# Attention and FFN over 32 sequences: inputs laid out turned, FFN passes placed by chunk, weight unpacking in the first iteration

### Which function is being tuned?

```python
x = x + xattn(layernorm(x), ctx, ctx, Wq, Wk, Wv, Wo, bo, g)
x = x + einsum('bsi,oi->bso', layernorm(x), w) + bias      # w 1024 x 1024

def xattn(q, k, v, ...):                    # 8 heads of 64
    qh, kh, vh = Wq q, Wk k, Wv v           # 512 x 1024
    qh = softmax(qh, axis=-2) * 64 ** -0.5  # over the 64 of a head
    kh = softmax(kh, axis=-1)               # over the 1024 columns
    context = einsum('bhdn,bhen->bhde', kh, vh)
    out = Wo einsum('bhde,bhdn->bhen', context, qh) + bo
    return out / max(norm(out), 1e-12) * g * sqrt(128)
```

### Which lines change?

- The context comes a second time, transposed in memory, and is loaded as cT by DMA; its transposes on TensorE and the copies on ScalarE go. Wq, Wk, Wo, the packed weights and the scales are also laid out transposed in memory, and their transposes go.
- All 16 weight units are in iteration -1. The scale is spread over its 64 rows by a product with a 0/1 matrix; DVE unpacks whole halves and does (q - 7.5) * step; ScalarE takes the high part, POOL the low part.
- A unit holds the even or the odd rows, so the second layernorm writes its result in that order (a strided read).
- FFN passes are placed by chunk of three passes (FFN_AT per slot) instead of by two chunks; in slot 7 they stand before the key transposes.
- Loads at the start are reordered; the factor 1/8 goes from the key sums into the constant product pT; DVE's addition of the first FFN half comes later in slot 4.

```diff
     [("qT", 2), ("kT", 0), ("kT", 1)],
-    [("qT", 3), ("cT", 0), ("kT", 2), ("kT", 3)],
-    [("qT", 4), ("cT", 1), ("kT", 4), ("kT", 5)],
+    [("qT", 3), ("kT", 2), ("kT", 3)],
+    [("qT", 4), ("kT", 4), ("kT", 5)],
     [("qT", 5), ("kT", 6), ("kT", 7)],
...
-W_UNITS = {-1: (0, 0, 0, 0, 2, 2, 2, 2), 0: (1, 1, 1, 1, 1, 1, 1, 1)}
+FFN_AT = (0, 1, 1, 3, 3, 3, 3, 2)
...
+            return (2 * i, 2 * i + 1) if isinstance(t, int) and t == -1 else ()
...
         def _(sp):
-            for k, w in ((1, wk), (3, wo), (0, wq), (2, wv)):
...
             sp.dma_start(cx[:], c_d[0:P, :]).then_inc(ctx_loaded, 16)
...
+            sp.dma_start(raw[:, 1, :], wk_t).then_inc(raw_loaded[1], 16)
+            for rows in range(2):
+                sp.dma_start(step[NG * rows:NG * (rows + 1), :], scale_t).then_inc(step_loaded, 16)
+            for v in range(2):
+                load_pair(sp, v)
+            sp.dma_start(xa[:], x_d[0:P, :]).then_inc(x_loaded, 16)
...
+                    until(sp, m_ready, m_done)
+                    sp.dma_start(cT[:], ct_d[bass.ds(value((t + 1) * N), N), :].rearrange("(c p) k -> p c k", p=P)
+                                 ).then_inc(ct_loaded, 16)
...
+            def spread_scale(v):
+
+                if v >= 2:
+                    pe.wait_ge(w_ready, 2 * (v - 2) + 2)
+                k, o = v // 2, slice(v % 2 * HALF, (v % 2 + 1) * HALF)
+                pe.matmul((ob, yb)[v % 2][:], spread[:, k * P:(k + 1) * P], step[:, o],
+                          start=True, stop=True).then_inc(w_spread, 1)
...
-                    if i == 1:
-                        if q:
-                            m_part(3)
+                    if i == 1 and q:
+                        m_part(3)
+                    if i == 2 and q_old:
+                        out_half(1, -1)
+                    if i == 7 and q:
+                        out_half(0, 0)
+                    if i < 4 and feed:
+                        for p in ffn_pieces(i):
+                            ffn(p)
+                    if i == 2 and q:
+                        a_part()
+                    if i == 3 and keys:
+                        k_logit(0)
+                    if i >= 4:
                         if feed:
-                            ffn(0)
-                    if i == 2:
-                        if q_old:
-                            out_half(1, -1)
-                        if feed:
-                            ffn(1)
-                        if q:
-                            a_part()
-                    if i == 3:
-                        if feed:
-                            ffn(2)
-                        if keys:
-                            k_logit(0)
-                        if feed:
-                            ffn(3)
-                    if 4 <= i <= 6:
-                        if i > 4 and keys:
-                            wait(pe, ctx_loaded, 16, t, 1, 16)
-                            turn_rows("cT", cx, (i - 5,))
-                        if feed:
-                            ffn(i)
+                            for p in ffn_pieces(i):
+                                ffn(p)
                         if keys:
                             turn_k(i - 4)
-                            k_logit(i - 3)
-                    if i == 7:
-                        if q:
-                            out_half(0, 0)
-                        if keys:
-                            turn_k(3)
-                        if feed:
-                            ffn(7)
+                            if i < 7:
+                                k_logit(i - 3)
...
-                    if 5 <= i <= 6 and keys:
-                        copy_c(i - 5)
...
+                        for u in units_of(t, i):
+                            act.wait_ge(w_ready, u + 1)
+                            nc.scalar.copy(wT_hi[w_at(u)], w_f[u % 4]).then_inc(wT_hi_done, 1)
...
+                nc.vector.scalar_tensor_tensor(out=w_f[u % 4], in0=w_i[u % 4], scalar=-7.5, in1=(ob, yb)[u // 2 % 2][:],
+                                               op0=ALU.add, op1=ALU.mult).then_inc(w_ready, 1)
...
-                        nc.vector.tensor_scalar(nrm[:], xr[:], mv2[:, 0:1], rs2[:], ALU.subtract, ALU.mult
-                                                ).then_inc(xn1_done, 1)
+                        nc.vector.tensor_scalar(nrm[:].rearrange("p (k e r) -> p k e r", k=4, e=2),
+                                                xr[:].rearrange("p (k r e) -> p k e r", k=4, e=2),
+                                                mv2[:, 0:1], rs2[:], ALU.subtract, ALU.mult).then_inc(xn1_done, 1)
...
+            def lo_w(u):
+
+                pool.wait_ge(wT_hi_done, u + 1)
+                nc.gpsimd.tensor_tensor(wT_lo[w_at(u)], w_f[u % 4], wT_hi[w_at(u)], ALU.subtract).then_inc(wT_lo_done, 1)
```

More of the change, by code:

```diff
@@ L42 @@
 NORM_MIN = 1e-12
+W_STEP = 2.0 / 15.0
 SLOTS = NC
@@ L52, with ffn_pieces @@
     [("qT", 2), ("kT", 0), ("kT", 1)],
-    [("qT", 3), ("cT", 0), ("kT", 2), ("kT", 3)],
-    [("qT", 4), ("cT", 1), ("kT", 4), ("kT", 5)],
+    [("qT", 3), ("kT", 2), ("kT", 3)],
+    [("qT", 4), ("kT", 4), ("kT", 5)],
     [("qT", 5), ("kT", 6), ("kT", 7)],
 ]
-PER = {"qT": 8, "ss": 2, "kT": 8, "cT": 2, "xT": 2, "wT": 1}
+PER = {"qT": 8, "ss": 2, "kT": 8, "xT": 2}
 UNITS = 2 * OUT // P
-W_UNITS = {-1: (0, 0, 0, 0, 2, 2, 2, 2), 0: (1, 1, 1, 1, 1, 1, 1, 1)}
[L63 to L68, removed]
+PAIRS = UNITS // 2
+FFN_AT = (0, 1, 1, 3, 3, 3, 3, 2)
+def ffn_pieces(i):
+    done = sum(FFN_AT[:i])
+    return range(done, done + FFN_AT[i])
 def t_delay(what, n):
-    return {"qT": 0 if n < 6 else -1, "ss": -1, "kT": 1, "cT": 1, "xT": -2, "wT": 0}[what]
+    return {"qT": 0 if n < 6 else -1, "ss": -1, "kT": 1, "xT": -2}[what]
 def t_jobs(t):
@@ L78, in t_jobs, with build @@
     for i, slot in enumerate(T_ORDER):
-        here = [("wT", u) for u in units_of(t, i)] + list(slot)
-        jobs += [(w, n) for w, n in here
-                 if t is None or w == "wT" or 0 <= t + t_delay(w, n) < B]
+        jobs += [(w, n) for w, n in slot if t is None or 0 <= t + t_delay(w, n) < B]
     return jobs
-def build(nc, x, ctx_in, wq, wk, wv, wo, bo, g, w_q4, w_scale, f_bias, out):
+def build(nc, x, ctx_in, ctx_t, wq_t, wk_t, wv, wo_t, bo, g, q4_t, scale_t, f_bias, out):
     x_d = x.rearrange("b c n -> (b c) n")
@@ L145, in build @@
         raw = kT
[L146 to L150, removed]
+        q4_i = [a[:, HALF * k:HALF * (k + 1)].bitcast(I32) for a in (xr, x1b) for k in range(2)]
+        w_f = [a[:, HALF * k:HALF * (k + 1)] for a in (nrm, o1) for k in range(2)]
+        w_i = [f.bitcast(I32) for f in w_f]
+        step = scratch[0:32, :]
+        spread = qs[0:32, 3, :]
         ones_f = sq[:, 0:P]
+        ones_w = sq[0:32, :]
         ql = [psum("ql0", [P, HID]), psum("ql1", [P, HID])]
@@ L162, in build @@
         raw_loaded, small_loaded = [sem(f"raw_loaded{k}") for k in range(4)], sem("small_loaded")
[L163 to L167, removed]
+        q4_loaded, ct_loaded = [sem(f"q4_loaded{k}") for k in range(4)], sem("ct_loaded")
+        ones_set, ident_set, raw_copied = sem("ones_set"), sem("ident_set"), sem("raw_copied")
+        p_ready, p_copied, smalls_set, s_gneg = sem("p_ready"), sem("p_copied"), sem("smalls_set"), sem("s_gneg")
+        whi_set, w_bits, w_ready, wT_hi_done, wT_lo_done, w_step = sem("whi_set"), sem("w_bits"), sem("w_ready"), sem("wT_hi_done"), sem("wT_lo_done"), sem("w_step")
+        step_loaded, spread_cut, spread_set, w_spread = sem("step_loaded"), sem("spread_cut"), sem("spread_set"), sem("w_spread")
         q_logits, k_logits, m_ready, a_ready = sem("q_logits"), sem("k_logits"), sem("m_ready"), sem("a_ready")
@@ L229, in pipeline, with w_at, load_pair, units_of @@
                 iteration(t)
-        def load_unit(eng, u):
-            at = slice(256 * (u % 2), 256 * (u % 2) + 256)
-            eng.dma_start(q4_i[u % 4], q4_d[u // 2, :, at]).then_inc(q4_loaded[u % 4], 16)
+        def w_at(u):
+            k, half, odd = u // 4, u // 2 % 2, u % 2
+            return (slice(None), 2 * k + odd, slice(half * HALF, (half + 1) * HALF))
+        def load_pair(eng, v):
+            k, o = v // 2, slice(v % 2 * HALF, (v % 2 + 1) * HALF)
+            eng.dma_start(q4_i[v % 4], q4_t[k * P:(k + 1) * P, o]).then_inc(q4_loaded[v % 4], 16)
+        def units_of(t, i):
+            return (2 * i, 2 * i + 1) if isinstance(t, int) and t == -1 else ()
         def three_passes(pe, dst, w_hi, w_lo, m_hi, m_lo, start, stop):
@@ L244, in _ @@
         def _(sp):
-            for k, w in ((1, wk), (3, wo), (0, wq), (2, wv)):
[L246 to L250, removed]
-            sp.dma_start(cx[:], c_d[0:P, :]).then_inc(ctx_loaded, 16)
-            sp.dma_start(w_s, scale_d).then_inc(small_loaded, 16)
+            sp.dma_start(cx[:], c_d[0:P, :]).then_inc(ctx_loaded, 16)
+            sp.dma_start(raw[:, 1, :], wk_t).then_inc(raw_loaded[1], 16)
[4 more added lines that the diff above has]
```

(155 more changed lines are left out.)

74 lines of the change are left out of this document (28 added, 46 removed).

### What did one profiled run look like?

How to read it: one execution, slowest core, us unless ns; L and a number is a source line. 1 busy time by engine, 2 the same in 40 slices (tenths; PEclk the granted TensorE clock), 3 DMA queues, 4 the chain that set the end, 5 groups by cost and what they waited for, 6 DMA issues and landing times.

```text
span 1572.8 us, 24679 instructions
## 1 busy us (share of the span) xinstructions
PE 1502.0 (96%) x7644; PEld 1136.6 (72%) x7644; DVE 1276.2 (81%) x2125; ACT 1043.2 (66%) x1686; POOL 828.1 (53%) x689
## 2 busy tenths in 40 slices
PE   5688999999999999999999999999999999999987
PEld 4456777777777777777777777777777777777765
DVE  6768888888888888888888888888888888888873
ACT  4357776666777666777666677766667776666752
POOL 3444555565455555555555555555554555565440
PEclk9999999999999999999999999999999999999999
DMA  4110011111111111111111111111111011111001
GB/s 115 34 40 28 28 55 40 53 53 40 45 35 53 40 53 53 40 40 40 53 40 53 53 40 40 40 53 40 53 53 40 27 53 41 53 53 44 23 27 41
DMA packets 23958, 71.13 MB, mean 45 GB/s; under 512 B 3712, under 2 KB 7296, under 8 KB 23936
## 3 DMA queue, kind: packets, MB, share of 16 engines
q1 hardware_dynamic: 22208, 69.28, 12.8%
q10 hardware_dynamic: 1728, 1.57, 0.4%
HBM read 54.07 MB, written 16.78 MB: 45 GB/s over the span
## 4 chain that ended last, share of the span: by engine, by line
PE 78%; DVE 8%; ACT 5%; POOL 4%; issue 4%; DMA 1%; SPq 0%; POOLq 0%; DVEq 0%
PE ob L396 12%; PE tb L349 6%; PE tb L340 6%; PE yb L236 6%; PE yb L238 6%; PE yb L237 6%; PE kl L236 3%; PE kl L238 3%; PE kl L237 3%; PE ob L238 3%; PE ob L236 3%; PE ql L238 3%; PE ql L236 3%; PE ql L237 3%; PE ob L237 3%
## 5 line engine op out<-in xcount | busy, mean ns | idle before, releaser
L878 POOL TENSOR_TENSOR qs<-qs,q_rz 128x512 f32<-128x512 f32 x256 | 267.8, 1046 | 392.6 <-DVE q_rz L722 391.9
L536 ACT ACTIVATE qs<-qs 128x512 f32<-128x512 f32 x256 | 162.7, 635 | 226.1 <-DVE qs L712 225.5
L531 ACT CAST qT_hi<-tb 128x512 fp32r<-128x512 f32 x256 | 150.7, 589 | 155.9 <-PE tb L340 155.9
L396 PE MATMUL ob<-kT,cT 128*128 128x512 f32 x512 | 240.3, 593 | 0.8 <-ACT o L565 0.8
L236 PE MATMUL yb<-wT_hi,xT_hi 128*128 128x512 f32 x504 | 219.8, 436 | 1.3 <-DVE x1b L752 0.8
L238 PE MATMUL yb<-wT_hi,xT_lo 128*128 128x512 f32 x504 | 200.3, 397 | 0.0
L237 PE MATMUL yb<-wT_lo,xT_hi 128*128 128x512 f32 x504 | 198.7, 394 | 0.0
L732 DVE TENSOR_REDUCE k_nmax<-kl 128x1 f32<-128x1024 f32 x128 | 155.8, 1217 | 44.3 <-PE kl L238 44.3
L712 DVE TENSOR_TENSOR qs<-ql,q_max 128x512 f32<-128x512 f32 x256 | 176.3, 689 | 0.0
L727 DVE TENSOR_TENSOR qT_lo<-tb,qT_hi 128x512 fp32r<-128x512 f32 x256 | 171.4, 670 | 3.9 <-ACT qT_hi L531 3.9
L718 DVE TENSOR_REDUCE q_rz<-qs 128x8 f32<-128x512 f32 x256 | 172.1, 672 | 2.8 <-ACT qs L536 2.7
(11 more groups left out here) (113 smaller groups left out, 3395.0 us busy)
## 6 DMA issues: line engine op xcount, KB each, us to landing
cx<-in_ctx_dram SPq DMA_DIRECT2D x32, 512.0 KB, 3.3
xa<-in_x_dram SPq DMA_DIRECT2D x32, 512.0 KB, 3.3
xr<-in_x_dram SPq DMA_DIRECT2D x32, 512.0 KB, 3.3
out_dram<-x1b SPq DMA_DIRECT2D x32, 512.0 KB, 2.6
xr<-in_L_ffn_weight_q_dram ACTq DMA_DIRECT2D x12, 128.0 KB, 2.1
bias_bc<-in_L_ffn_bias_dram SPq DMA_DIRECT2D x1, 512.0 KB, 4.9
xr<-in_L_ffn_weight_q_dram SPq DMA_DIRECT2D x4, 128.0 KB, 5.7
kT<-in_L_xattn_Wk_dram SPq DMA_DIRECT2D x1, 256.0 KB, 3.0
```

Of the source, the lines that this page charges most:

```text
L396: mm = pe.matmul(ob[:], cT[:, c, :], kT[:, c, :], start=(c == 0), stop=(c == NC - 1))
L536: nc.scalar.activation(qs[:, i % 4, :], qs[:, i % 4, :], ACT.Exp).then_inc(q_exp, 1)
L878: nc.gpsimd.tensor_tensor(v, v, q_rz[:, i % 4, :].unsqueeze(2).to_broadcast([P, HEADS, DH]), ALU.mult).then_inc(q_scaled, 1)
```

### How fast was the old version?

| what | value |
|---|---|
| time, median of 3 | 1574.07 us (1573.49 to 1574.18) |
| profiled execution: its own time | 1574.48 us |
| profiled execution: span | 1572.8 us |
| busy: PE, DVE, ACT, POOL | 96%, 81%, 66%, 53% |
| granted TensorE clock | 0.99 |
| one iteration in the middle, from a context product to the next (794.96 to 841.08) | 46.12 us |
| TensorE transposes of the context (cx), 256 of them | 38.9 us busy |
| TensorE waits for POOL's low part of the squares, 32 times | 12.4 us |
| TensorE waits for POOL's weight units, 12 times | 16.7 us |
| mean DMA rate | 45 GB/s |

### What was predicted before the run?

TensorE, 96% busy at 46.1 us an iteration, was taken to set the steady-state time. From 1574 us, 31 us more in the steady state and 25 us less at the start gave 1580 us, range 1552 to 1600.

### Did it help?

The edit cost 1.7% of the run time.

The changed kernel takes 1600.24 us (median of 4, 1597.92 to 1602.03) against 1573.85 us: a ratio of 1.0167, 95% interval 1.0149 to 1.0185. It is 26 us slower. The profiled execution's span is 1599.4 us.

What follows compares the result with a forecast made beforehand.

Steps and rivals of the forecast that it cites:

- The end of an iteration: Slot 7: two chunks ahead of the last key transposes bring these 1.4 us later, pushing the context product back about 0.9.
- The steady state: Each iteration: 1.6 to 2.3 us lost against 0.86 gained, so 0.75 to 1.45 slower, likely 1.0, or 31 us.
- The context transposes: Eight transposes leave TensorE in every iteration: 0.86 us an iteration gained, 27 us over 31.
- The squares: Second sum of squares, waiting 0.30 us for POOL's low part: one chunk leaves ahead of it, wait grows 0.7 to 1.4.
- The start: First iteration and iteration 0 together: 25 us less, from 3 and 22 us.
- Iteration -1: First iteration at the start: sixteen weight units but neither transposes nor strided unpacking, given 3 us less.
- Iteration 0: At the start, without its eight weight units: about 34 us instead of 56, 22 us less.
- The other side: Steady state: ScalarE and POOL, rid of context copies, run ahead, no new waits; about 1522 us. Chance of faster: 0.29.
- the two waits: Steady state: new waits at the second sum of squares and the context product, together 1.6 to 2.3 us an iteration.

### Why was the prediction wrong?

The forecast was 6 us slower (1580); measured are 26 us slower. The main cause of the measured slowdown is the new order at the end of an iteration: the FFN passes stand ahead of the last key transposes, so ScalarE copies these transposes later, empties the output bank later, and TensorE's context product waits. With that order alone put back the kernel took 1568.5 instead of 1600.2 us, and an iteration 46.17 instead of 47.30 us (mean of 29 iterations, here and below). That loss was forecast. The step that failed is the start, forecast at 25 us less: it brought 5.1 us, and the missing 20 us are nearly the whole miss.

- *The end of an iteration: "Transposes that come 1.4 us later push it back by about 0.9."* Right. The stretch from the first output product to the context product grew from 6.16 to 7.14 us, and went back to 6.13 us with the order.
- *The steady state: 0.75 to 1.45 us an iteration slower, likely 1.0.* Right as a sum, with 1.18 us measured in the mean, but by luck: two of its terms were wrong, and they cancelled.
- *The context transposes: 0.86 us an iteration gained.* Wrong. With all FFN passes placed as before, and only the transposes gone, an iteration took 46.09 us against 46.12 us before, with new waits of TensorE for the key exponentials in the two slots that the transposes had left; by the starts of its passes they cost 0.47 and 0.49 us, about what was taken out. What holds these slots is a chain: key transposes, the next key product (TensorE), its maximum (DVE), its exponential (ScalarE), the next transposes. One turn took 5.26 and 5.33 us there, 5.24 and 5.33 before. With half the columns of two DVE operations left out, the second turn fell to 5.11 us, and in it each step waited for the one before. Nothing that was tried made the chain itself shorter.
- *The squares: a wait that grows by 0.7 to 1.4 us.* The wait grew as told, from 0.30 to 1.44 us, but the new places of the FFN passes cost nothing to speak of. With the passes of slots 1 to 6 put back the wait fell to 0.29 us, and an iteration took 47.22 instead of 47.30 us: the waits for exponentials came in its place. The three chunks in slots 5 and 6 fill the time that the transposes left, and the missing chunks show as a wait at the squares. A run that removes this wait without moving work elsewhere was not made.
- *The start: 25 us less.* This is the step that failed. Two terms of it were off. Iteration -1, "I give it 3 us less", took 11.4 us more. That term was a guess over the work of the sixteen units; most of what decides is TensorE's order. Each scale product there waits for DVE to scale the units two pairs back, and the key work stands behind it. The first key product came at 24.80 instead of 15.99 us, and two key slots stood 3.18 us each behind DVE. With the key work put ahead of the scale products, the first context product came at 46.49 instead of 56.58 us, and the time fell to 1592.2 us. The other 4.3 us of this term stay open. Iteration 0, forecast at 34 us, took 38.4, which is 16.5 us less than before and not 22. The 34 went by the busy time of DVE in a slot, of which its own terms give only 27 us (8 x 2.8 and 4 x 1.2), and left out the chain of the keys: three maxima in a row start 5.05 us apart there (72.88, 77.93, 82.98), each behind a wait for its key product. What else holds iteration 0 was not tried.
- *The other side: 1522 us if the two waits do not open.* Even without the wait in slot 7 the kernel took 1568 us. The start is 20 us of the difference, and the transposes' time, which came back as other waits, the rest.
- *Two suspects that the traces clear.* DVE's second layernorm write with the strided read takes 0.81 us as before, and no wait of TensorE for the load of cT appears among its waits.

The Trainium skill ("Perfetto Trace Analysis", Identifying the Most-Contended Engine) says that TensorE's matmul busy share is not a good measure of how close it is to roofline. No run here measures the roofline; what the traces show beside it is that with TensorE 96% busy, 0.86 us of its work an iteration could go and an iteration got only 0.03 us shorter.

### What carries over to other kernels?

Work taken off the busiest engine counts only as far as the chain behind it has slack: before a gain is written down, add up the chain across the engines in the slot that the work leaves, step by step with its waits, and not the busy time of one engine. When filler work is moved in an in-order queue, ask which engine's next step starts at what it now stands ahead of; here passes worth 1.4 us moved ahead of a transpose cost 1.1 us an iteration, and scale products ahead of key products cost 10 us at the start. A wait that grows is not a loss before a run with it removed is shorter.

### What did the runs show of the hardware?

DVE's unpacking got slow beside POOL. One right shift with mask over 128x512 took 0.41 us at best, and 2.55 us here (DVE, then POOL, of the changed kernel):

```profile
7.62 2.55 DVE L685 TENSOR_SCALAR nrm<-xr 128x512 int32<-128x512 int32 x1
...
17.14 0.41 DVE L685 TENSOR_SCALAR nrm<-x1b 128x512 int32<-128x512 int32 x1
```

```profile
7.07 2.82 POOL L908 TENSOR_TENSOR c_lo<-cx,c_hi 128x1024 fp32r<-128x1024 f32 x1 [3.92 <-ACT c_hi L612]
```

The slow one ends at 10.17 us, just after POOL's subtraction at 9.89. The Trainium skill ("SBUF — State Buffer", Summary: rules for kernel authors) says that when DVE runs in a two-port mode beside GpSimd, the operation that is issued second is fully blocked until the first is done. These rows agree: DVE's started 0.55 us after POOL's. In which mode DVE ran, no trace here shows.

A wait of 3 us on TensorE cost more than the wait. In the changed kernel it stood still from 27.7 to 30.85 us, until DVE had scaled a unit, and from 31 to 37 us the granted clock was 0.50, the level of 1.2 GHz; the passes of the key product there (35.04 to 36.75) start 0.43 us apart, and 0.23 in the steady state. In the run with one chunk each moved back into slots 1 and 2 the same came after a wait of 2.77 us in an iteration, with a granted clock of 0.50 from 889.50 to 892.00. The first key product at 24.80 us also has its passes 0.43 us apart, where the view gives a granted clock of 1.00; why stays open. The scale products, 32 rows by 512 columns in float32, took 2.07 us for two at 30.85 us.

The key chain of this kernel (transposes, key product over 1024 columns, maximum, exponential) took 5.05 us a turn in iteration 0 of the changed kernel and 5.11 us in the steady state with two DVE operations halved, where no engine's other work stood in it. The maximum is 1.22 us of it and the exponential 1.1.
